# Last weighing of the expert outputs on VectorE, and one more weight slot of each kind

### What is the reference?

```python
h = xf @ shared_w1 + shared_b1                       # shared expert, 512 -> 768
z = swiglu5(h, ...) @ shared_w2 + shared_b2          # 384 -> 512
gate_probs = softmax(xf @ gate_w + gate_b)
w, idx = top_k(gate_probs, 2);  w = w / sum(w)       # two experts of 16 for a token
he = einsum('nd,edh->enh', xf, expert_w1) + expert_b1
te = swiglu5(he, ...)
oe = einsum('enh,ehd->end', te, expert_w2) + expert_b2
y = sum over the two experts of w * oe
return x + y + z
```

### What does the change do?

GpSimd issues the ten gathers one behind the other and does no arithmetic. VectorE, after its turns, waits for each tile's two gathers and does two fused multiply-and-adds into MX. The weight slots become 7 and 5: the area of slots begins earlier and ends later, its first slot lies over the shared expert's first matrix (SW1), its end over bias rows that are no longer used. The slot of expert e is (e + 1) % 7 for the first kind, so that expert 6 takes the slot over SW1, and its load is issued once the shared expert's first half has been read out; the fifth second matrix is issued once the shared expert is done. The rows of biases (ROWS) move into the area of YT, so the first one's load also waits for the shared expert's first half. The tables that tell each block's slot get the new arithmetic and one more copy.

```diff
-S1, S2 = 6, 4
+S1, S2 = 7, 5
+LATE1, LATE2 = S1 - 1, S2 - 1
...
+        SW1 = EWS[:, 0:EW1_WORDS].rearrange("p (k n) -> p k n", k=KD)
...
+        def hidden_slot(e):
+            return (e + 1) % S1
+        def hidden_loads(e):
+            return sum(hidden_slot(x) == hidden_slot(e) for x in range(e + 1))
...
-        ROWS = [nc.alloc_sbuf_tensor_at("ROWS0", ...), YTFREE[:, 0:RW], FREE[:, 0:RW]]
+        ROWS = [YTFREE[:, r * RW:(r + 1) * RW] for r in range(3)]
...
             sp.wait_ge(vec_filled, RV.count(("x2", GNN, 3, T - 1)))
-            for e in range(max(S1, S2)):
-                if e < S1:
-                    load_hidden(e)
-                if e < S2:
+            for e in range(LATE1):
+                load_hidden(e)
+                if e < LATE2:
                     load_output(e)
...
             sp.wait_ge(rows_placed, 16)
+
+            sp.wait_ge(vec_drained, RV.count(("sh", T - 1, 1)))
             for i, r0 in enumerate((0, BLOCK)):
                 sp.dma_start(ROWS[0][r0:r0 + BLOCK], turn_rows[i].partition_broadcast(BLOCK)).then_inc(row_loaded[0], 16)
+            load_hidden(LATE1)
+            sp.wait_ge(vec_filled, RV.count(("so", T - 1)))
+            load_output(LATE2)
             sp.wait_ge(routed, 1)
...
-            def weigh_tokens(t):
-                pool.wait_ge(gathered[t], 16 * 2)
-                for c in range(2):
-                    nc.gpsimd.tensor_scalar(GOT[:, t, c, :], GOT[:, t, c, :], CW[:, t, c:c + 1], 1.0, ALU.mult, ALU.mult).then_inc(weighed, 1)
-                pool.wait_ge(weighed, 4 * t + 2)
-                nc.gpsimd.tensor_tensor(GOT[:, t, 0, :], GOT[:, t, 0, :], GOT[:, t, 1, :], ALU.add).then_inc(weighed, 1)
-                pool.wait_ge(weighed, 4 * t + 3)
-                nc.gpsimd.tensor_tensor(MX[:, t, :], GOT[:, t, 0, :], MX[:, t, :], ALU.add).then_inc(weighed, 1)
-
             for t in range(T):
                 for c in range(2):
                     pool.indirect_dma_start(out=GOT[:, t, c, :], ...).then_inc(gathered[t], 16)
-                if t:
-                    weigh_tokens(t - 1)
-            weigh_tokens(T - 1)
...
+            for t in range(T):
+                dve.wait_ge(gathered[t], 16 * 2)
+                then(V.scalar_tensor_tensor(out=MX[:, t, :], in0=GOT[:, t, 0, :], scalar=CW[:, t, 0:1], in1=MX[:, t, :], op0=ALU.mult, op1=ALU.add))
+                V.scalar_tensor_tensor(out=MX[:, t, :], in0=GOT[:, t, 1, :], scalar=CW[:, t, 1:2], in1=MX[:, t, :], op0=ALU.mult, op1=ALU.add)\
+                    .then_inc(y_ready, 1)
```

More of the change, by code:

```diff
@@ L211, in gps_layer @@
         ZG = EXPB[0:P, :].rearrange("p (t d) -> p t d", t=T)
-        XAGAIN = QK[0:P].rearrange("p a k n -> p (a k n)")[:, 0:T * D].rearrange("p (t d) -> p t d", t=T)
+        XAGAIN = QK[0:P].rearrange("p a k n -> p (a k n)")[:, 2400:2400 + T * D].rearrange("p (t d) -> p t d", t=T)
         QT, KT = QK[:, 0], QK[:, 1]
@@ L268, in gps_layer @@
         assert offset["W"] == offset["ARENA"] + 4 * 10240
[L269 to L273, removed]
+        FREE = nc.alloc_sbuf_tensor_at("FREE", [128, 2392], F32, offset=offset["QK"])
+        SW2 = FREE[:, 0:1536].rearrange("p (k n) -> p k n", k=KI)
+        SB1 = FREE[0:P, 1536:2304]
         SB2 = ATTRS[0:P, 768:1280]
[L275 to L280, removed]
+        GATEB = FREE[0:P, 2304:2320]
+        SACT = FREE[0:P, 2320:2328]
+        GATEW = FREE[:, 2328:2392].rearrange("p (k e) -> p k e", k=KD)
+        EWS = nc.alloc_sbuf_tensor_at("EWS", [128, S1 * EW1_WORDS + S2 * EW2_WORDS], F32, offset=offset["QK"] + 4 * 2392)
         EW1 = EWS[:, 0:S1 * EW1_WORDS].rearrange("p (s k n) -> p s k n", s=S1, k=KD)
+        SW1 = EWS[:, 0:EW1_WORDS].rearrange("p (k n) -> p k n", k=KD)
         EW2 = EWS[:, S1 * EW1_WORDS:].rearrange("p (s k n) -> p s k n", s=S2, k=KI)
@@ L294, in gps_layer @@
         UC = [EXPB[:, 1792 + s * 384:1792 + (s + 1) * 384] for s in range(2)]
-        ROWS = [nc.alloc_sbuf_tensor_at("ROWS0", [128, RW], F32, offset=offset["ROWB"])[:, :], YTFREE[:, 0:RW], FREE[:, 0:RW]]
+        ROWS = [YTFREE[:, r * RW:(r + 1) * RW] for r in range(3)]
+        GATHERED = nc.alloc_sbuf_tensor_at("GATHERED", [BLOCKS, RW], F32, offset=offset["ROWB"])[:, :]
         EB1, EACT = [r[:, 0:2 * NI] for r in ROWS], [r[:, 2 * NI:RW] for r in ROWS]
@@ L334, in gps_layer @@
         STORES, STORESF = TRB[:, 966:968].bitcast(I32), TRB[:, 968:970]
-        GATHERED = ROWS[0][0:BLOCKS]
         BLKS1 = TRB[:, 744:744 + BLOCKS].bitcast(I32)
@@ L339, in gps_layer @@
         ROUND = TRB[:, 864:864 + BLOCKS]
+        BLKE = TRB[:, 984:984 + BLOCKS]
         PASTF = TRB[:, 912:928]
         PAST1, PAST2 = TRB[:, 928:944].bitcast(I32), TRB[:, 944:960].bitcast(I32)
-        GOT = ARENA[0:P, 0:T * 2 * D].rearrange("p (t c d) -> p t c d", t=T, c=2)
+        GOT = EWS[0:P, 3 * EW1_WORDS:3 * EW1_WORDS + T * 2 * D].rearrange("p (t c d) -> p t c d", t=T, c=2)
         PRM = sb("PRM", [NE + 1, 8])
@@ L360, in gps_layer @@
         gathered = [sem(f"gathered{t}") for t in range(T)]
-        o_filled, o_drained, weighed, outputs_stored, y_stored = sem("o_filled"), sem("o_drained"), sem("weighed"), sem("outputs_stored"), sem("y_stored")
+        o_filled, o_drained, y_ready, outputs_stored, y_stored = sem("o_filled"), sem("o_drained"), sem("y_ready"), sem("outputs_stored"), sem("y_stored")
         XT_BANK, H_BANK, TT_BANK, O_BANK = [banks[0], banks[1]], [banks[2:4], banks[4:6]], banks[6], banks[7]
@@ L911, in load_hidden @@
             def load_hidden(e):
-                sp.dma_start(EW1[:, e % S1], A["L0_ffn_expert_w1"][e].rearrange("(k p) n -> p k n", p=128)).then_inc(ew1_loaded[e % S1], 16)
+                sp.dma_start(EW1[:, hidden_slot(e)], A["L0_ffn_expert_w1"][e].rearrange("(k p) n -> p k n", p=128)).then_inc(ew1_loaded[hidden_slot(e)], 16)
             def load_output(e):
@@ L933, in _ @@
                     past = sp.value_load(PAST1[0:1, e:e + 1], min_val=1, max_val=TURNS)
-                    sp.wait_ge(ew1_loaded[e % S1], 16 * (e // S1 + 1))
+                    sp.wait_ge(ew1_loaded[hidden_slot(e)], 16 * hidden_loads(e))
                     sp.wait_ge(h_filled, past)
@@ L946, in _ @@
             for t in range(T):
-                sp.wait_ge(weighed, 4 * t + 4)
+                sp.wait_ge(y_ready, t + 1)
                 sp.dma_start(out[t * P:t * P + SPLIT, :], MX[0:SPLIT, t, :]).then_inc(y_stored, 16)
@@ L1047, in hidden_arrived @@
             def hidden_arrived(e):
-                pool.wait_ge(ew1_loaded[e % S1], 16 * (e // S1 + 1))
+                pool.wait_ge(ew1_loaded[hidden_slot(e)], 16 * hidden_loads(e))
                 nc.gpsimd.tensor_tensor(zero[0:1, 8 + e:9 + e], zero[0:1, 2:3], zero[0:1, 3:4], ALU.add).then_inc(ew1_ready, 1)
@@ L1053, in output_arrived @@
                 nc.gpsimd.tensor_tensor(zero[0:1, 32 + e:33 + e], zero[0:1, 2:3], zero[0:1, 3:4], ALU.add).then_inc(ew2_ready, 1)
[L1055 to L1058, removed]
+            for e in range(LATE1):
+                hidden_arrived(e)
+                if e < LATE2:
                     output_arrived(e)
+            hidden_arrived(LATE1)
+            output_arrived(LATE2)
             for e in range(NE):
@@ L1930, in block_tables @@
             def block_tables():
[L1933 to L1938, removed]
+                then(V.tensor_scalar(BLKE, BLKF, 1.0, None, ALU.add))
+                then(V.tensor_copy(BLKN, BLKE))
+                for blks, place, most, n_slots in ((BLKS1, BLKE, NE, S1), (BLKS2, BLKF, NE - 1, S2)):
+                    then(V.tensor_scalar(ROUND, place, float(n_slots), None, ALU.is_ge))
+                    for n in range(2, most // n_slots + 1):
+                        then(V.scalar_tensor_tensor(out=ROUND, in0=place, scalar=float(n * n_slots), in1=ROUND, op0=ALU.is_ge, op1=ALU.add))
+                    then(V.scalar_tensor_tensor(out=blks, in0=ROUND, scalar=-float(n_slots), in1=place, op0=ALU.mult, op1=ALU.add))
                 ct = CMP[:, 0:NE * TURNS].rearrange("p (e b) -> p e b", e=NE)
```

### Where does the old version spend its time?

The page is one execution under the profiler, slowest core; times in us unless marked ns, Lnnn a source line. Parts: engine busy times, 40 slices in busy tenths (PEclk is TensorE's granted clock), DMA queues, the critical chain, the costliest instruction groups (busy, mean ns, idle before and its releaser), DMA issues.

```text
span 1249.4 us, 15707 instructions
## 1 busy us (share of the span) xinstructions
PE 1106.4 (89%) x5833; PEld 806.4 (65%) x5833; DVE 743.2 (59%) x1411; ACT 538.0 (43%) x933; POOL 300.0 (24%) x254
## 2 busy tenths in 40 slices
PE   3998988799999899799999689989999888997991
PEld 2954657788786355698888467778998643443430
DVE  7555767876662566654375999957534572442340
ACT  2354644433144563463332355555432123664660
POOL 6003000144434545444110222220000050000018
PEclk9998999899999899999999889989999799998995
DMA  8985100123332111122256033320420863789833
GB/s 233 252 215 187 76 2 34 35 70 69 71 94 69 2 2 2 36 69 70 68 152 177 0 81 81 81 77 34 159 74 1 315 208 93 211 259 368 297 97 111
DMA packets 97377, 141.65 MB, mean 113 GB/s; under 512 B 47275, under 2 KB 47397, under 8 KB 96679
## 3 DMA queue, kind: packets, MB, share of 16 engines
q1 hardware_dynamic: 38774, 84.03, 19.6%
q0 software_dynamic: 49488, 40.51, 15.7%
q10 hardware_dynamic: 9042, 16.13, 4.2%
HBM read 111.57 MB, written 28.88 MB: 112 GB/s over the span
## 4 chain that ended last, share of the span: by engine, by line
PE 67%; DVE 20%; ACT 4%; DMA 3%; POOL 2%; issue 2%; ACTq 1%; SPq 0%; POOLq 0%; DVEq 0%
PE bank L471 18%; PE bank L726 13%; PE bank L826 6%; PE bank L536 5%; PE bank L460 5%; PE bank L542 3%; PE bank L840 3%; PE bank L560 3%; DVE YT L1696 2%; PE bank L753 2%; DVE TRB L1565 2%; DMA EWS<-in_L_ffn_expert_w_dram 1%; DVE YT L1671 1%; PE bank L583 1%; DVE ROWB L1696 1%
## 5 line engine op out<-in xcount | busy, mean ns | idle before, releaser
L1001 POOL DMA_INDIRECT pair_table<-ATTRS,idx x80 | 168.2, 2102 | 303.4 <-DMA pair_table<-ATTRS,idx 188.6
L471 PE MATMUL bank<-YHIGH,WHIGH 128*128 128x314 f32 (+1 forms) x576 | 181.5, 315 | 13.1 <-DVE YLOW L1451 5.5
L471 PE MATMUL bank<-YHIGH,WLOW 128*128 128x314 f32 (+1 forms) x576 | 178.2, 309 | 0.0
L471 PE MATMUL bank<-YLOW,WHIGH 128*128 128x314 f32 (+1 forms) x576 | 178.1, 309 | 0.0
L471 PEld LDWEIGHTS bank<-YHIGH,WHIGH 128*128 128x128 f32 x576 | 110.9, 193 | 17.5 <-issue 11.5
L826 PE MATMUL bank<-EWS,ZB 128*64 x288 | 101.9, 498 | 10.3 <-ACT EW1B L1350 9.5
L471 PEld LDWEIGHTS bank<-YLOW,WHIGH 128*128 128x128 f32 x576 | 110.5, 192 | 0.2
L471 PEld LDWEIGHTS bank<-YHIGH,WLOW 128*128 128x128 f32 x576 | 110.4, 192 | 0.0
L1277 ACT ACTIVATE ARENA<-bank,COLS 128x314 f32<-128x314 f32 (+1 forms) x96 | 49.7, 523 | 120.2 <-PE bank L471 120.2
L726 PE MATMUL bank<-WHIGH,HTHIGH 128*125 128x512 f32 x240 | 96.1, 400 | 0.0
L726 PE MATMUL bank<-WHIGH,HTLOW 128*125 128x512 f32 x240 | 95.3, 397 | 0.0
(11 more groups left out here) (361 smaller groups left out, 2365.2 us busy)
## 6 DMA issues: line engine op xcount, KB each, us to landing
EWS<-in_L_ffn_expert_w_dram SPq DMA_DIRECT2D x16, 1536.0 KB, 15.2
W<-in_L_mix_W_dram SPq DMA_DIRECT2D x16, 1024.0 KB, 5.3
EWS<-in_L_ffn_expert_w_dram SPq DMA_DIRECT2D x16, 768.0 KB, 14.5
pair_table<-zero POOLq DMA_DIRECT2D x5, 2441.4 KB, 43.4
ARENA<-pair_table POOLq DMA_DIRECT2D x5, 2441.4 KB, 15.0
W<-in_L_gnn_W_dram SPq DMA_DIRECT2D x8, 1024.0 KB, 5.2
slot_in<-zero POOLq DMA_DIRECT2D x18, 256.0 KB, 3.6
slot_out<-EXPB ACTq DMA_DIRECT2D x18, 256.0 KB, 5.2
```

The source lines that it names most:

```text
L471: ins = pe.matmul(b[:, 0:n], Wp[:, w, k, m * 128:(m + 1) * 128], X[:, k, n0:n0 + n], start=(k == 0 and i == 0), stop=(k == KD - 1 and i == 2))
L1001: pool.indirect_dma_start(out=pair_table[:, :], out_offset=bass.IndirectOffsetOnAxis(ap=idx[:, j:j + 1], axis=0), in_=VC[:, j, :], in_offs ...
```

### How long did it take before?

| What | Value |
|---|---|
| Median of 3 runs (lowest to highest) | 1250.91 us (1249.37 to 1252.69) |
| Profiled execution, its span | 1251.34 us, 1249.4 us |
| Busy: TensorE, VectorE, ScalarE, GpSimd | 1106.4, 743.2, 538.0, 300.0 us |
| First matrix: load, size, median time to landing | 1536 KB, 15.2 us |
| Second matrix: load, size, median time to landing | 768 KB, 14.5 us |
| First ten expert loads issued | from 972.93 us on |
| Seventh first matrix, fifth second matrix issued | 1052.27, 1063.03 us |
| Last output copy of the turns on VectorE | 1222.72 us, for 0.69 us |
| VectorE add 125x512 (line 1791), mean | 690 ns |

### Faster or slower?

Change in run time: -1.7%.

The changed kernel takes 1229.43 us (median of 4 runs, 1228.52 to 1233.41) against 1251.34 us before (4 runs, 1249.37 to 1252.69): a ratio of 0.9832, 95% interval 0.9806 to 0.9858, or 21.9 us less. The profiled execution took 1228.52 us with a span of 1226.8 us, 22.6 us shorter than the span before.

What follows compares the result with a forecast made beforehand. The prediction took the GpSimd chain of gathers and arithmetic to bound the kernel's end, with late weights stalling the expert loop second. It summed 1250.9 - 15 - 10 = 1225.9 us and predicted 1226 us, range 1220 to 1233.

Steps and rivals of the forecast that it cites:

- The end: Kernel's tail from first gather to end: +24 us in place of +39.2, a gain of about 15 us.
- The last gather is issued: In the tail: ten unbroken gathers at a pitch of about 1.5 us, the last issued 13.6 us after the first.
- it lands: In the tail: the last gather lands 5.5 to 6.5 us after its issue.
- VectorE would have caught up by then: In the tail: by the last landing, about +20 us, VectorE has done four tiles at two operations of some 0.7 us each.
- one tile's work and one store would remain: After the last landing: the last tile adds 1.5 us and the store 2.7 us.
- The expert loop: Expert turns: 12.6 us lost to weights requested only when a slot frees; one more slot of each kind recovers 10.
- the requests move ahead: Expert loop: one more slot of each kind moves every later weight request one expert ahead.
- the extra loads fall into idle DMA time: Expert loop: the two extra loads fall at about 1035 to 1050 us, where the DMA engines are mostly idle.
- that full stretch: Expert loop: DMA engines nearly full between 1113 and 1150 us, so only 10 of the 12.6 us were counted.
- The first turns: Slower case, chance 0.02: late loads and rows waiting for the shared expert delay first turns over 25 us, ending about 1255.
- The sum: Whole kernel: 1250.9 less 15 for the tail and 10 for the expert loop, 1225.9 us; faster 0.96.

### Why was the prediction nearly right, and where it missed?

**The main cause.** The kernel got 21.9 us faster above all because the weighing of the gathered rows left GpSimd. At the end of the kernel GpSimd had five tiles of 4.0 us of arithmetic between and behind its gathers; VectorE does a tile in 1.5 us, and does four of the five while the gathers still run. The stretch from the first gather to the end fell from 39.2 to 25.3 us. With the new end alone (unbroken gathers, weighing on VectorE) the kernel took 1239.02 us against 1251.7, 12.7 us less; with the gathers unbroken but the arithmetic on GpSimd behind them that stretch was 38.2 us, so the order of the gathers itself is worth 1.0 us. The change also makes two fused passes out of four; as no run has two passes on GpSimd, the share of the fewer passes and that of the other engine are not shown apart. One more weight slot of each kind gave the rest: alone it took the kernel to 1244.72 us, 7.0 less.

**The end: right, 1 us too good.** The prediction put the new end at 24 us behind the first gather and got 25.3. Two terms were short. The last gather is issued 14.1 us after the first (predicted 13.6; the three pitches between the first four gathers before, 1.54 us in the mean, give 13.9). And it lands 6.9 us after its issue (predicted 5.5 to 6.5, from a gather with no output store beside it). The new end brings such stores forward: VectorE's finished tiles are stored while the last gathers are under way. With ten unbroken gathers but the arithmetic left on GpSimd, where the first store is issued 5.3 us behind the last gather, that gather landed after 5.5 us; in the three kernels with VectorE's weighing the last landed after 6.9 to 8.4. So the late landing goes with the stores; that they cause it was not tried by itself. That VectorE would have caught up by then, and that one tile's work and one store would remain, came out: it waited 2.01 us for the last tile. The Trainium skill, GPSIMD Engine Reference, section "Engine selection", advises VectorE for elementwise work and puts GpSimd at about half its speed for two inputs; here an add of 125x512 took 1.26 us on GpSimd and 0.69 on VectorE (with one input in PSUM), which agrees.

**The expert loop: right in its mechanism, mis-sized.** The prediction counted on 10 of the 12.6 us lost to late weights; the trace shows 6.8 us less between the first load and the first gather. The step that failed is this term. That the requests move ahead, and that the extra loads fall into idle DMA time, was right: they are issued at 1029.42 and 1041.84 us (before, the DMA engines moved nothing from 1031 to 1046), the late first matrix is requested 8.9 us sooner after the first expert load, and the wait of 10.48 us for it is gone. But the next wait in line grew, from 4.10 to 6.90 us: ScalarE came for expert 12's second matrix 10.6 us sooner after the first expert load than before, the matrix only 8.0 us sooner. Its request stood 5.4 us earlier, but it still took 16.2 us from there (18.8 before), in a full queue: between 1130 and 1170 us the DMA engines are busy to 90% or more in every microsecond and move 233 to 426 GB/s. With three quarters of two first matrices that stand ahead of it left out (2.3 MB), the matrix arrived 5.9 us sooner after an equally timed request, the wait fell to 0.89 us, and the loop shrank by another 5.9 us in the trace (the median by 2.6, with overlapping runs). Whether a further slot, and with it a still earlier request, would help as well was not run. The share that an earlier request can give was to be counted against that full stretch; the prediction named the stretch, but let it end at 1150 us, where the kernel before is as full up to 1170 at least, and took off only 2.6 us for it.

**The first turns: not held up.** The way in which it could have ended slower, first turns delayed by the late loads, did not come: the first turn's hidden part was transposed 84.6 us after the first expert load, before and after, so neither the late loads nor the added copy in the tables held it up.

**The sum.** Predicted 25 us, measured 21.9: the loop gave 3.2 less and the end 1.1 less than thought. In the two profiled runs 1.9 us came from ahead of the experts, which is scatter and brought the total nearer to the forecast by luck: the first load's issue varied by 3.6 us over six traces, whichever the layout.

### What carries over to other kernels?

Arithmetic on the engine that issued the last DMAs stood in this kernel's end with its whole 20 us, whether between the issues or behind them; with an engine that is free there, what remained was the issue, one landing, one tile and one store. The deeper prefetch gave 6.8 of 12.6 us here, as its later requests went into a full queue: add up the bytes that stand ahead of the late transfer before counting its whole wait as gain. When a wait in a loop is removed, look for the next one on the same engine, which moves closer by what was saved.

### What did the runs show of the hardware?

The landing of a gather of 125 rows of 2 KB varied more than expected at the end of an unbroken run of ten: 6.9, 7.4 and 8.4 us from the issue of the last one in three kernels with the same end, where the second gather before the change landed after 5.5. That moves the end of these kernels by up to 1.5 us. In all three the first finished tiles are stored while the last gathers are under way; with ten unbroken gathers and no store until 5.3 us behind the last one, that one took 5.5 us. The stores are therefore the likely cause, not a shown one, and why the three differ among themselves stays open.
